# Two-layer graph kernel: plain experts in single blocks of 128 rows, two tiles together at the start of the wide projection, the result stored in three parts

## Chip, cores and metric

One core of one Trainium2 chip. The metric is the device time of one execution in microseconds (us). Three runs of the kernel before gave 3218.08, 3218.8 and 3221.08 us, median 3218.8.

## What is computed

1250 nodes with 768 features go through two layers, in fp32. Each layer adds a graph part and an attention part to x, and then a layer of experts. The parts that the change touches:

```python
# layer 0, plain experts: 8 experts, 2 chosen per node
scores = xn @ router_w.T + router_b;  top_probs, ids = top_k(softmax(scores), 2)
x = x + sum_k w_k * (xn @ expert_w[ids_k].T + expert_b[ids_k])
# layer 1, second graph convolution, its projection
h2 = h1 @ W2                      # h1: 1250 x 2048, W2: 2048 x 768
# layer 1, gated experts: 16 experts, 2 chosen per node; then the result x is returned
```

The 2500 (node, expert) rows of layer 0 go to the eight experts as 314, 443, 218, 319, 302, 286, 299 and 319 rows: this follows from the reference and its inputs and depends on nothing else. Every expert has a weight of 768 x 768 fp32.

## The kernel before

A constant P is 128 (partitions), NT is 125 (nodes in a tile), TILES is 10, FC is 6 (chunks of 128 features), D is 768, HALF is 384. The kernel is a row of stages, one after the other; within a stage every engine has its own program and they meet at semaphores. Each fp32 matrix product is made of three passes on TensorE (`three_passes`, L1193 to 1197): both operands are split in a rounded high part, written by ScalarE, and the low rest, written by VectorE, and high*high, high*low and low*high are summed.

**Router and scatter.** `router_stage` (L909) counts the rows of every expert and gives each expert whole groups of `size` rows: 256 (`GROUP`) for the plain experts, 128 for the gated ones. `scatter_stage` writes the rows to their slots in a DRAM buffer. `NG0` is the greatest number of groups, `more_quads` the number of turns of the loop beyond the first and the last.

**Plain experts, `block_stage` (L1221 to 1382), called "e0".** A group is two blocks of 128 rows with one weight. A turn is four blocks, thus two groups, and turns are whole: 8 turns, 16 groups and 32 blocks are run (the rows above fill 15 groups of 256). SyncE's queue loads the block's rows (L1274, 384 KB, waits until the block two before is transposed) and, when a group opens, the weight of the next group in two parts of 1152 KB (L1268, L1270; each waits until that buffer's old content is split, buffers alternate by group). TensorE (L1283 to 1313) transposes the next block's rows with six instructions and then does 36 matmuls for this block: 6 chunks x 2 halves x 3 passes. ScalarE's order in a block's step is: high part of the next rows (L1326), one high part of a weight (L1316 when a group opens, L1321 otherwise), the result out of PSUM (L1333) and its store of 384 KB (L1336). VectorE takes the low parts: L1368 for rows, L1358 and L1363 for weights.

**Gated experts, `gated_block_stage` (L1404), "e1".** Here blocks are single: 28 blocks, and each loads its own weight, in three parts of 768 KB (L1461), beside 384 KB of rows in and 384 KB of rows out. The class `Single` numbers its blocks. The change does not touch this stage.

**Wide projection, `project_wide_stage` (L2718 to 2808).** 10 tiles of 125 nodes, 16 chunks of 128 input features, two halves of the 768 outputs (the second with two further columns). A tile of h1 (1000 KB) goes through one buffer; its high (ScalarE, L2778) and low part (VectorE, L2799) have two buffers. The weight's 16 chunks (384 KB each, L2744) go through two buffers and are split (L2783, L2805) into arrays that hold all 16. SyncE's order: tile 0, the 16 chunks, tiles 1 to 9. TensorE's order: tile by tile, half by half, 16 chunks x 3 passes; in the first half of tile 0 it waits for each chunk's split. ScalarE's order: tile 0 high, 16 chunks high, tile 1 high, then per tile the two results out of PSUM (L2789, L2790) and the high part of the tile two further on.

**Combine and store.** `combine_stage` (L1144) gathers each node's two expert rows with indirect DMAs of POOL (L1158, four buffers), weighs and adds them (VectorE, L1171, L1173), transposes them on TensorE (L1188) and adds them to x (L1167, twice per tile). It is called "c0" after the plain experts and "c1" at the end. Then `store_stage` (L2907) writes the whole result with one DMA of 3750 KB (L2912).

Of the kernel before, what the change touches and what calls it, by code (L numbers as in the profile page):

```python
# [34 lines left out]
GROUP = 2 * P  # L35
NG0 = (2 * T // GROUP + 8 + 1) // 2 * 2
NG1 = (2 * T // P + 16 + 1) // 2 * 2
SLOTS = max(NG0 * GROUP, NG1 * P)
# [49 lines left out]
def tile_cols(t):  # L88
    return slice(t * NT, (t + 1) * NT)
# [819 lines left out]
def router_stage(k, name, E, rw_dram, rb_dram, renormalise, comb_dram, NG, size):  # L909
# [9 lines left out]
    with ExitStack() as ctx:  # L919
# [25 lines left out]
        with nc.Block(no_gpsimd_drain=True) as block:  # L945
# [11 lines left out]
            def _(pool):  # L957
# [6 lines left out]
                nc.gpsimd.iota(thr[:], [[size, TILES]], base=0, channel_multiplier=0,  # L964
# [36 lines left out]
            def _(dve):  # L1001
# [59 lines left out]
                ch.then(nc.vector.tensor_scalar(nblk[:], start[:, 0:E], float(size), None, ALU.mult))  # L1061
# [82 lines left out]
def combine_stage(k, name, rows_dram):  # L1144
# [4 lines left out]
    with ExitStack() as ctx:  # L1149
        y = k.sb(f"{name}_y", [NT, 4, 2, D], ctx=ctx)  # L1150
        with nc.Block() as block:  # L1151
            @block.gpsimd
# [47 lines left out]
class Block:  # L1200


    def __init__(self, i, m, end=False):
        self.i, self.m = i, m
        self.j, self.x = 4 * i + m, m % 2
        self.g, self.w = 2 * i + m // 2, m // 2
        self.opens = m % 2 == 0
        self.first = isinstance(i, int) and i == 0 and m == 0
        self.last, self.last_group = end and m == 3, end and m >= 2

    def next(self):
        return Block(self.i, self.m + 1) if self.m < 3 else Block(self.i + 1, 0)

    def before(self):
        return Block(self.i, self.m - 1) if self.m > 0 else Block(self.i - 1, 3)

    def next_group(self):
        return Block(self.i, 2) if self.w == 0 else Block(self.i + 1, 0)


def block_stage(k, name, NG, E, w_dram, rows_dram):  # L1221

    nc, ps = k.nc, k.ps
    WC = FC * D
    W1 = WC // 2  # L1230
    s = {n: k.sem(f"{name}_{n}") for n in (
        "x_turned", "x_high", "x_split", "w_high", "w_split", "v_high", "v_split", "y_done", "y_out")}
    used = s["y_done"]
    xl, wl, vl, st = ([k.sem(f"{name}_{n}{h}") for h in range(2)] for n in ("x_in", "w_in", "v_in", "stored"))
    with ExitStack() as ctx:
        w = k.sb(f"{name}_w", [P, 2, WC], ctx=ctx)
        whi = k.sb(f"{name}_wh", [P, 2, WC], F32R, ctx=ctx)
        wlo = k.sb(f"{name}_wl", [P, 2, WC], F32R, ctx=ctx)
        x = k.sb(f"{name}_x", [P, 2, D], ctx=ctx)
        xhi = k.sb(f"{name}_xh", [P, 2, FC, P], F32R, ctx=ctx)  # L1240
        xlo = k.sb(f"{name}_xl", [P, 2, FC, P], F32R, ctx=ctx)
        y = k.sb(f"{name}_y", [P, 2, D], ctx=ctx)

        def run(eng, step):


            more = eng.value_load(k.more_quads[0:1, 0:1], min_val=0, max_val=NG // 2 - 2)
            for m in range(4):
                step(Block(0, m))
            with eng.Fori(1, more + 1) as i:  # L1250
                for m in range(4):
                    step(Block(i, m))
            for m in range(4):
                step(Block(more + 1, m, end=True))
            return Block(more + 1, 3)

        def ge(eng, sem, value):

            if not isinstance(value, int) or value > 0:
                eng.wait_ge(sem, value)  # L1260

        with nc.Block(no_gpsimd_drain=True) as block:
            @block.sync
            def _(sp):
# [7 lines left out]
                def step(b):  # L1272
                    ge(sp, s["x_turned"], b.j - 1)
                    sp.dma_start(x[:, b.x, :], rows_dram[bass.ds(b.j * P, P), :]).then_inc(xl[b.x], 16)  # L1274
                    if b.opens and not b.last_group:
                        weights_in(b.next_group())
# [1784 lines left out]
```

## Time and profile before

| | us |
|---|---|
| median of three runs | 3218.8 |
| profiled execution, its time | 3212.79 |
| its span, first to last instruction | 3211.0 |
| TensorE matmul busy (share of the span) | 2711.8 (84%) |
| VectorE busy | 1607.7 (50%) |
| ScalarE busy | 860.9 (27%) |

Times in the trace are counted from the start of the span. A share of the whole span says little here, since stages with different limits follow each other; stages are read from stretches of the span. "Granted clock" is TensorE's clock as a share of its full 2.4 GHz (0.50 is 1.2 GHz). "DMA share" is the mean busy share of the 16 DMA engines (1.0 is full). The busy time of a matmul in the rows is from its start to its modelled end and overlaps the next one; how fast they follow is the number of instructions by the length of a stretch.

### The profile page before, as it was taken

Reading aid. Unit: us, or ns where it says so; the run is one execution under the profiler, and the core shown is the slowest. Engines: PE = TensorE matmul, PEld = TensorE weight load, DVE = VectorE, ACT = ScalarE, POOL = GpSimd, SP = SyncE. Lnnn points to the kernel's source line nnn. Section 1 sums busy time; section 2 is a strip of 40 time slices with the busy share of each in tenths; the row PEclk is TensorE's granted clock in tenths of the full one; section 3 lists DMA queues with packets and bytes.
Section 4 is the critical chain, followed back from the end, with each engine's and each line's share of the span. In section 5 each row is a group of like instructions: output and inputs, shape, how many; then the busy total and the mean of one; then the engine's idle time right before and its main releaser. Section 6 shows DMA issues by size and latency. Waiting matters only on the chain. (4 is left out here: it accounts for less than half of the span.)

```text
span 3211.0 us, 32772 instructions
## 1 busy us (share of the span) xinstructions
PE 2711.8 (84%) x11979; PEld 2084.8 (65%) x11979; DVE 1607.7 (50%) x2462; ACT 860.9 (27%) x1208; POOL 258.2 (8%) x251
## 2 busy tenths in 40 slices
PE   4996988899669967999889969999697796893994
PEld 4994554497559956966687745555597354763883
DVE  4347976533335545122236348887212735313995
ACT  3100012021125513211122234443211301213881
POOL 0000000000210030000000023332000310002003
PEclk9998998999569978998799989999698896896996
DMA  5300004320178832100113252210423000108996
GB/s 162 127 21 8 8 24 152 112 85 1 42 255 283 273 126 80 35 15 14 49 57 117 79 128 62 60 38 30 133 65 89 3 0 1 59 7 291 418 418 205
DMA packets 116972, 331.45 MB, mean 103 GB/s; under 512 B 43524, under 2 KB 53405, under 8 KB 110101
## 3 DMA queue, kind: packets, MB, share of 16 engines
q1 hardware_dynamic: 79380, 251.02, 23.0%
q10 hardware_dynamic: 19552, 48.00, 4.0%
q0 software_dynamic: 17920, 30.81, 3.6%
q8 instruction: 78, 1.28, 0.2%
q14 instruction: 42, 0.34, 0.0%
HBM read 242.09 MB, written 87.61 MB: 103 GB/s over the span
## 5 line engine op out<-in xcount | busy, mean ns | idle before, releaser
L2309 PE MATMUL ps<-g_p,g_h 125*128 125x418 f32 x960 | 341.0, 515 | 25.8 <-DVE g_p L2407 25.8
L2309 PEld LDWEIGHTS ps<-g_p,g_h 125*128 125x128 f32 x960 | 182.5, 190 | 182.1 <-issue 182.0
L1196 PE MATMUL ps<-e_wh,e_xh 128*128 128x384 f32 (+1 forms) x552 | 200.1, 362 | 0.0
L1196 PE MATMUL ps<-e_wl,e_xh 128*128 128x384 f32 (+1 forms) x552 | 195.0, 353 | 0.0
L1196 PE MATMUL ps<-e_wh,e_xl 128*128 128x384 f32 (+1 forms) x552 | 194.9, 353 | 0.0
L1588 DVE TENSOR_TENSOR e_wl<-e_w,e_wh 128x1536 fp32r<-128x1536 f32 x84 | 145.0, 1752 | 12.1 <-ACT e_wh L1537 12.1
L2546 PE MATMUL ps<-g_p,normed 125*128 125x418 f32 x360 | 130.0, 523 | 17.4 <-DVE g_p L2659 17.4
L1196 PE MATMUL ps<-w_hi,h_hi 128*125 128x384 f32 (+1 forms) x320 | 114.3, 357 | 34.5 <-DVE w_lo L2805 34.5
L2400 DVE SCALAR_TENSOR_TENSOR ps<-g_rows,g_logits,normed 125x418 f32<-125x418 f32 x120 | 127.1, 1068 | 22.6 <-ACT normed L2330 10.5
L559 PE MATMUL ps<-hot_src,hot_dst 125*125 125x418 f16 x588 | 125.1, 367 | 3.6 <-DVE hot_dst L503 3.6
L708 PE MATMUL ps<-counts,x 125*128 125x418 f32 x360 | 127.2, 515 | 0.0
L1537 ACT ACTIVATE e_wh<-e_w 128x1536 fp32r<-128x1536 f32 x84 | 122.0, 1488 | 13.4 <-DMA e_w<-in_L_experts 13.4
L2546 PEld LDWEIGHTS ps<-g_p,normed 125*128 125x128 f32 x360 | 69.4, 193 | 77.5 <-issue 77.5
L2380 POOL TENSOR_TENSOR normed<-normed,g_p 125x418 f32<-125x418 f32 x108 | 109.7, 1015 | 122.6 <-DVE g_p L2407 119.2
L502 DVE TENSOR_SCALAR hot_src<-index_row,edge_float 125x1254 f16<-125x1254 f16 x196 | 106.5, 543 | 25.1 <-PE ps L552 23.7
L1196 PE MATMUL ps<-attT_lo,la_hi 128*125 128x384 f32 x360 | 103.7, 342 | 12.9 <-DVE attT_lo L342 12.3
L1196 PE MATMUL ps<-w_lo,h_hi 128*125 128x384 f32 (+1 forms) x320 | 111.8, 349 | 0.0
L1196 PE MATMUL ps<-w_hi,h_lo 128*125 128x384 f32 (+1 forms) x320 | 111.7, 349 | 0.0
L1196 PEld LDWEIGHTS ps<-e_wh,e_xl 128*128 128x128 f32 x552 | 104.3, 189 | 7.0
L559 PEld LDWEIGHTS ps<-hot_src,hot_dst 125*125 125x125 f16 x588 | 71.3, 142 | 57.6 <-DVE hot_dst L503 43.1
L1196 PEld LDWEIGHTS ps<-e_wh,e_xh 128*128 128x128 f32 x552 | 104.6, 190 | 5.8
L1196 PEld LDWEIGHTS ps<-e_wl,e_xh 128*128 128x128 f32 x552 | 104.6, 189 | 5.8
(455 smaller groups left out, 5837.3 us busy)
## 6 DMA issues: line engine op xcount, KB each, us to landing
e_w<-in_L_experts SPq DMA_DIRECT2D x84, 768.0 KB, 10.6
e_w<-in_L_experts SPq DMA_DIRECT2D x32, 1152.0 KB, 6.3
e_x<-expert_rows SPq DMA_DIRECT2D x60, 384.0 KB, 7.6
expert_rows<-e_y ACTq DMA_DIRECT2D x60, 384.0 KB, 7.0
expert_rows<-la_zeros ACTq DMA_DIRECT2D x9, 1536.0 KB, 14.5
wa_w<-in_L_W SPq DMA_DIRECT2D x16, 768.0 KB, 4.7
h<-normed SPq DMA_DIRECT2D x48, 209.0 KB, 1.9
h_tile<-h SPq DMA_DIRECT2D x10, 1000.0 KB, 5.6
```

Source lines behind the costliest of these rows:

```text
L502: nc.vector.tensor_scalar(hs[:, u, :], idx[:], ef[:, 0, bass.ds(e, 1)], None, ALU.is_equal)
L559: mm = nc.tensor.matmul(ps[0:NT, b + c, 0:CW], hd[:, u, :], hs[:, u, cols(c)], start=False, stop=False, skip_group_check=True)
L708: mm = nc.tensor.matmul(ps[:, 3 * (f % 2) + c, 0:CW], k.x_node[:, t, P * f:P * f + P], k.counts[:, t, cols(c)], start=(t == 0), stop=(t == ...
L1196: mm = nc.tensor.matmul(out, lhs[a], rhs[b], start=(start and m == 0), stop=(stop and m == 2))
L1537: nc.scalar.activation(whi[:, b.x, part], w[:, b.x, part], ACT.Copy).then_inc(s[n + "_high"], 1)
L1588: nc.vector.tensor_tensor(wlo[:, b.x, part], w[:, b.x, part], whi[:, b.x, part].bitcast(F32), ALU.subtract)\
L2309: mm = nc.tensor.matmul(ps[:, f, 0:CW], h_sb[:, i % 2, t, P * f:P * f + P], pr[:, n % 2, t, :], start=(t == 0), stop=(t == TILES - 1))
L2380: nc.gpsimd.tensor_tensor(sm[:, n % 2, :], sm[:, n % 2, :], pr[:, n % 2, t, :], ALU.add)\
L2400: nc.vector.scalar_tensor_tensor(out=t1(m), in0=rows[0:NT, i, 0, cols(c)], scalar=k.al[:, t, i:i + 1], in1=t2[:, m % 2, :], op0=ALU.add, o ...
L2546: mm = nc.tensor.matmul(ps[:, f, 0:CW], h_sb[:, t, P * f:P * f + P], pr[:, n % 2, t, :], start=(t == 0), stop=(t == TILES - 1))
```

## The change

1. **Plain experts.** Groups of 128 rows: `router_stage` loses the argument `size` (it is P for both), `NG0` goes from 18 to 28 (SLOTS stays 4608). `block_stage` is rewritten with `Single`: a turn is two blocks, each block loads its own weight in two parts of 1152 KB. SyncE's step loads rows, part a and part v of the block two further on; ScalarE and VectorE split both parts of the next block in every step; everything has two buffers, as before.
2. **Wide projection.** A third buffer for the weight's chunks; tile 1 is loaded after three chunks; ScalarE and VectorE take tile 1's high and low part after two chunks; TensorE does tiles 0 and 1 together, chunk by chunk (per chunk 2 tiles x 2 halves x 3 passes), then tiles 2 to 9 as before.
3. **Store.** `store_stage` is gone; in `combine_stage` "c1" SyncE stores tiles 0 to 3, 4 to 7 and 8 to 9 when each set has been added.

The class `Block` is removed and `Single` moves up unchanged. The diff, cut:

```diff
-GROUP = 2 * P
-NG0 = (2 * T // GROUP + 8 + 1) // 2 * 2
+NG0 = (2 * T // P + 8 + 1) // 2 * 2
...
+            @block.sync
+            def _(sp):
+                if out_dram is not None:
+                    for a, b in ((0, 4), (4, 8), (8, TILES)):
+                        sp.wait_ge(added, 2 * b)
+                        sp.dma_start(out_dram[:, :, NT * a:NT * b], k.xT[:, :, NT * a:NT * b]).then_inc(stored, 16)
+                    sp.wait_ge(stored, 48)
...
+                def x_in(b):
                     ge(sp, s["x_turned"], b.j - 1)
                     sp.dma_start(x[:, b.x, :], rows_dram[bass.ds(b.j * P, P), :]).then_inc(xl[b.x], 16)
-                    if b.opens and not b.last_group:
-                        weights_in(b.next_group())
+                def part_in(b, n):
+                    part, landed = PART[n]
+                    e = sp.value_load(k.group_expert[0:1, bass.ds(b.j, 1)], min_val=0, max_val=E - 1)
+                    ge(sp, s[n + "_split"], b.j - 1)
+                    sp.dma_start(w[:, b.x, part], w_dram[bass.ds(e, 1), :, part].rearrange("e p n -> (e p) n")).then_inc(landed[b.x], 16)
+                def all_in(b):
+                    x_in(b)
+                    part_in(b, "a")
+                    part_in(b, "v")
+                def step(b):
+                    if not b.end:
+                        all_in(b.second())
+                for m in range(2):
+                    all_in(Single(0, m))
...
                 def product(b):
                     pe.wait_ge(s["x_split"], b.j + 1)
-                    if b.opens:
-                        pe.wait_ge(s["w_split"], b.g + 1)
                     ge(pe, s["y_out"], b.j - 1)
                     for f in range(FC):
-                        if D * f == W1 and b.opens:
-                            pe.wait_ge(s["v_split"], b.g + 1)
+                        if f == 0:
+                            pe.wait_ge(s["a_split"], b.j + 1)
+                        if D * f == WA:
+                            pe.wait_ge(s["v_split"], b.j + 1)
...
+                def high(b, n):
+                    part, landed = PART[n]
+                    act.wait_ge(landed[b.x], 16 * (b.i + 1))
+                    ge(act, s["y_done"], b.j - 1)
+                    nc.scalar.activation(whi[:, b.x, part], w[:, b.x, part], ACT.Copy).then_inc(s[n + "_high"], 1)
...
                     if not b.last:
                         x_high(b.next())
-                    if b.opens and not b.last_group:
-                        weights_high(b.next_group())
-                    if not b.opens and not b.last_group:
-                        rest_high(b.next_group())
+                        high(b.next(), "a")
+                        high(b.next(), "v")
                     y_out(b)
...
+    RW = 3
...
                 tile_in(0)
-                for i in range(KC):
-                    if i >= 2:
-                        sp.wait_ge(w_split, i - 1)
-                    sp.dma_start(w[:, i % 2], w_dram[:, i, :]).then_inc(w_in[i % 2], 16)
-                for t in range(1, TILES):
+                for i in range(RW):
+                    weights_in(i)
+                tile_in(1)
+                for i in range(RW, KC):
+                    weights_in(i)
+                for t in range(2, TILES):
                     tile_in(t)
...
+                pe.wait_ge(a_split, 1)
+                for c in range(KC):
+                    pe.wait_ge(w_split, c + 1)
+                    for t in range(2):
+                        if c == 0:
+                            pe.wait_ge(h_split, t + 1)
+                        for h in range(2):
+                            mm = product(t, h, c)
+                            if c == KC - 1:
+                                mm.then_inc(done, 1)
+                for t in range(2, TILES):
                     pe.wait_ge(h_split, t + 1)
                     for h in range(2):
+                        pe.wait_ge(out, 2 * t + h - 3)
                         for c in range(KC):
+                            mm = product(t, h, c)
                         mm.then_inc(done, 1)
...
                 for i in range(KC):
-                    act.wait_ge(w_in[i % 2], 16 * (i // 2 + 1))
-                    nc.scalar.activation(whi[:, i, 0:D], w[:, i % 2], ACT.Copy).then_inc(w_high, 1)
-                tile_high(1)
+                    act.wait_ge(w_in[i % RW], 16 * (i // RW + 1))
+                    nc.scalar.activation(whi[:, i, 0:D], w[:, i % RW], ACT.Copy).then_inc(w_high, 1)
+                    if i == 1:
+                        tile_high(1)
...
-        combine_stage(k, "c1", rows)
-        store_stage(k, k.xT, out_f)
+        combine_stage(k, "c1", rows, out_f)
```

## Rows read from the trace of the kernel before

**Rows 1.** The page's 40 slices of the span: GB/s that the DMA moved.

```profile
GB/s 162 127 21 8 8 24 152 112 85 1 42 255 283 273 126 80 35 15 14 49 57 117 79 128 62 60 38 30 133 65 89 3 0 1 59 7 291 418 418 205
```

**Rows 2.** Busy time by stretch: length, busy us (instructions), clock, DMA share, GB/s.

```profile
936.70:1102.30 165.60, 165.60 (x1009) 164.83 (x1008) 83.94 (x48) 87.50 (x72) 0.00 (x0) 1.00 0.83 285
2955.20:3126.00 170.80, 167.09 (x875) 144.99 (x874) 162.62 (x162) 143.88 (x161) 0.00 (x0) 1.00 1.02 418
919.00:928.00 9.00, 1.54 (x6) 1.15 (x6) 2.71 (x2) 4.61 (x3) 0.00 (x0) 0.50 1.00 416
```

**Rows 3.** Groups, plain expert stage: line, engine, tiles, count, busy us, mean ns.

```profile
L1316 ACT ACTIVATE e_wh<-e_w 128x2304 fp32r<-128x2304 f32 x16 | 34.0, 2124 | 0.0
L1358 DVE TENSOR_TENSOR e_wl<-e_w,e_wh 128x2304 fp32r<-128x2304 f32 x16 | 40.9, 2558 | 16.6 <-ACT e_wh L1316 16.6
L1368 DVE TENSOR_TENSOR e_xl<-ps,e_xh 128x768 fp32r<-128x768 f32 x32 | 30.6, 958 | 97.6 <-ACT e_xh L1326 97.6
```

**Rows 4.** DMA issues: tiles, queue, count, KB each, median us to landing.

```profile
e_w<-in_L_experts SPq DMA_DIRECT2D x32, 1152.0 KB, 6.3
e_x<-expert_rows SPq DMA_DIRECT2D x60, 384.0 KB, 7.6
expert_rows<-e_y ACTq DMA_DIRECT2D x60, 384.0 KB, 7.0
h_tile<-h SPq DMA_DIRECT2D x10, 1000.0 KB, 5.6
out_y<-x SPq DMA_DIRECT2D x1, 3750.0 KB, 10.8
```

**Rows 5.** Timeline of the plain expert stage, its first and last steps.

```profile
912.07 0.40 SPq L1268 DMA_DIRECT2D e_w<-in_L_experts  x1
921.81 1.54 PE L1286 MATMUL ps<-ident,e_x 128*128 128x128 f32 x6 [25.49 <-DMA e_x<-expert_rows]
929.55 0.67 PE L1196 MATMUL ps<-e_wh,e_xh 128*128 128x384 f32 x1
...
1100.19 2.56 DVE L1358 TENSOR_TENSOR e_wl<-e_w,e_wh 128x2304 fp32r<-128x2304 f32 x1 [1.06 <-ACT e_wh L1316]
...
1102.89 0.42 PE L1196 MATMUL ps<-e_wh,e_xh 128*128 128x384 f32 x1
...
1150.15 0.81 ACT L1333 ACTIVATE e_y<-ps 128x768 f32<-128x768 f32 x1 [5.35 <-PE ps L1196]
```

**Rows 6.** Timeline of the second expert stage, SP queue.

```profile
3058.03 4.45 SPq L1461 DMA_DIRECT2D e_w<-in_L_experts  x3
...
3126.01 10.08 SPq L1461 DMA_DIRECT2D e_w<-in_L_experts  x3
```

**Rows 7.** Busy time by stretch, wide projection: waiting stretch, then one warm tile.

```profile
2260.00:2299.00 39.00, 19.46 (x46) 12.34 (x46) 14.88 (x16) 11.80 (x14) 0.00 (x0) 0.50 0.58 163
2310.30:2327.20 16.90, 16.90 (x98) 16.90 (x97) 2.24 (x1) 2.82 (x4) 0.00 (x0) 1.00 0.24 62
```

**Rows 8.** Timeline of the wide projection: tile 0, last wait, full clock, tile 2.

```profile
2257.48 2.24 DVE L2799 TENSOR_TENSOR h_lo<-h_tile,h_hi 128x2000 fp32r<-128x2000 f32 x1 [7.07 <-ACT h_hi L2778]
...
2298.99 0.68 PE L1196 MATMUL ps<-w_hi,h_hi 128*125 128x384 f32 x1 [1.65 <-DVE w_lo L2805]
...
2303.59 0.34 PE L1196 MATMUL ps<-w_hi,h_lo 128*125 128x386 f32 x1
...
2310.79 1.89 ACT L2778 ACTIVATE h_hi<-h_tile 128x2000 fp32r<-128x2000 f32 x1
```

**Rows 9.** Timeline of the kernel's end: adds of tiles 3 and 7, the store.

```profile
3181.93 1.00 DVE L1167 TENSOR_TENSOR x<-x,ps 128x375 f32<-128x375 f32 x2
...
3194.59 0.99 DVE L1167 TENSOR_TENSOR x<-x,ps 128x375 f32<-128x375 f32 x2
...
3199.65 0.41 SPq L2912 DMA_DIRECT2D out_y<-x  x1
```

**Rows 10.** Busy time by stretch, gathers of the last combine.

```profile
3182.00:3187.00 5.00, 3.02 (x12) 2.24 (x12) 4.05 (x8) 0.00 (x0) 3.63 (x3) 0.50 0.85 254
```

More of the change, by code:

```diff
@@ L34 @@
 EPS = 1e-5
-GROUP = 2 * P
-NG0 = (2 * T // GROUP + 8 + 1) // 2 * 2
+NG0 = (2 * T // P + 8 + 1) // 2 * 2
 NG1 = (2 * T // P + 16 + 1) // 2 * 2
-SLOTS = max(NG0 * GROUP, NG1 * P)
+SLOTS = NG1 * P
 BIG = -1.0e30
@@ L906, in _, with router_stage @@
                 roots(2)
-def router_stage(k, name, E, rw_dram, rb_dram, renormalise, comb_dram, NG, size):
+def router_stage(k, name, E, rw_dram, rb_dram, renormalise, comb_dram, NG):
     nc, ps = k.nc, k.ps
@@ L963, in _ @@
                 pool.wait_ge(consts, 2)
-                nc.gpsimd.iota(thr[:], [[size, TILES]], base=0, channel_multiplier=0,
+                nc.gpsimd.iota(thr[:], [[P, TILES]], base=0, channel_multiplier=0,
                                allow_small_or_imprecise_dtypes=True).then_inc(consts, 1)
@@ L1060, in _ @@
                                                 start[0:1, 1:E + 1].unsqueeze(1).broadcast_to([1, NG, E]), ALU.is_ge))
-                ch.then(nc.vector.tensor_scalar(nblk[:], start[:, 0:E], float(size), None, ALU.mult))
+                ch.then(nc.vector.tensor_scalar(nblk[:], start[:, 0:E], float(P), None, ALU.mult))
                 ch.step(nc.vector.tensor_reduce(bex[:], past[:], AX_X, ALU.add))
@@ L1141, in _, with combine_stage @@
                 pool.wait_ge(sent, 16 * 2 * TILES)
-def combine_stage(k, name, rows_dram):
+def combine_stage(k, name, rows_dram, out_dram=None):
     nc, ps = k.nc, k.ps
@@ L1197, in three_passes @@
     return mm
[L1200 to L1218, printed above, removed]
@@ L2724, in project_wide_stage @@
     w_high, w_split, h_high, h_split = (k.sem(n) for n in ("w2_high", "w2_split", "h1_high", "h1_split"))
-    w_in, h_in = [k.sem(f"w2_in{h}") for h in range(2)], k.sem("h1_in")
+    w_in, h_in = [k.sem(f"w2_in{h}") for h in range(RW)], k.sem("h1_in")
     with ExitStack() as ctx:
-        w = k.sb("w2_w", [P, 2, D], ctx=ctx)
+        w = k.sb("w2_w", [P, RW, D], ctx=ctx)
         whi = k.sb("w2_hi", [P, KC, D + 2], F32R, ctx=ctx)
@@ L2804, in _ @@
                     dve.wait_ge(w_high, i + 1)
-                    nc.vector.tensor_tensor(wlo[:, i, 0:D], w[:, i % 2], whi[:, i, 0:D].bitcast(F32),
+                    nc.vector.tensor_tensor(wlo[:, i, 0:D], w[:, i % RW], whi[:, i, 0:D].bitcast(F32),
                                             ALU.subtract).then_inc(w_split, 1)
-                for t in range(1, TILES):
+                    if i == 1:
+                        tile_low(1)
+                for t in range(2, TILES):
                     tile_low(t)
@@ L2904, in _ @@
                     nc.vector.tensor_tensor(k.xT[:, o, cols(c)], ps[:, 4 + y % 4, 0:CW], k.xT[:, o, cols(c)], ALU.add).then_inc(y_out, 1)
-def store_stage(k, src, out_dram):
-    stored = k.sem("y_stored")
-    with k.nc.Block(no_gpsimd_drain=True) as block:
-        @block.sync
-        def _(sp):
-            sp.dma_start(out_dram, src[:, :, 0:T]).then_inc(stored, 16)
-            sp.wait_ge(stored, 16)
 def program(nc, a, out):
```

258 lines of the change are left out of this document (118 added, 140 removed).

## The prediction, made before the change was run

> **What bounds the kernel now.** I read the page's slices first, to see where the DMA is full and where it rests; then the stages that the change touches, by their stretches, their instructions in order of time and their DMA issues. The slices show it near 280 GB/s in the plain experts (slices 12 to 14) and at 418 in the gated ones (slices 38 and 39) [rows 1]: two stages of one kind with different limits. In the middle of the plain experts TensorE is busy all the time at full clock, 1009 instructions in 165.6 us, while the DMA share is 0.83 [rows 2]. A block is 42 instructions, so 42 x 165.6 / 1009 = **6.89 us, set by TensorE**. The gated stage is the other case: DMA share 1.02 at 418 GB/s, with gaps on TensorE [rows 2]. It moves per block what the plain stage will move after the change (2304 KB of weights, 384 KB of rows in, 384 KB out), and its loads repeat every (3126.01 - 3058.03) / 9 = 7.55 us [rows 6].
>
> **Part 1, plain experts.** Blocks: 32 are run now (32 low parts of rows [rows 3]). In groups of 128 the eight experts need 3, 4, 2, 3, 3, 3, 3 and 3 blocks, 24, an even number, so no block is idle. No count is close to a multiple of 128 (256 less 218 is the nearest from below), so this doesn't hang on rounding. TensorE loses 8 x 6.89 = 55 us of work. Weight loads grow from 16 to 24, and that decides: 3072 KB a block is 3.146 MB, at 418 GB/s **7.53 us a block, more than TensorE's 6.89**. The limit changes from TensorE to DMA.
>
> The stage's end by the DMA: 24 x 2688 KB in, and some 22 stores of 384 KB [rows 4] that go before the last weight lands, are 66.1 + 8.6 = 74.7 MB, 178.7 us at 418. The first transfer needs some 3.2 us more: rows of block 0 now land behind 2.75 MB (6.6 us) and are met 9.7 us after the first issue, 921.81 - 912.07 [rows 5]. So the last part lands at 912.07 + 3.2 + 178.7 = 1094.0. Behind it are its high part 2.12, low part 2.56 [rows 3], the second half of the product (18 of the 42 instructions of 6.89 us, 3.0) and 0.4 of hand-over: the last result is taken out at 1102.1 instead of 1150.15 [rows 5]. **-48.0 us.** The first product starts earlier too (rows of block 1 land behind 3.15 MB, at 912.07 + 3.2 + 7.5 = 922.8, instead of behind 5.5 MB; 924.4 against 929.55 [rows 5]), but with the DMA as the limit that isn't added again.
>
> What else is in the loop: ScalarE now splits both parts in each step, 2 x 2.12 and two moves of 0.81, 5.9; VectorE 2 x 2.56 + 0.96 = 6.1 [rows 3, 5]. Both are below 7.5. The high part waits for the result of the block before the current one, and behind it stands the current block's result. Now the low part of the first weight part ends at 1100.19 + 2.56 = 1102.75, just before the first matmul that could use it, 1102.89 [rows 5]; with such a part in every step there is no slack at 6.89 us, but some 0.6 at 7.5. A buffer is refilled as soon as its low part is done, some 9 us before ScalarE wants the new content (a product of 36 matmuls, some 6 us, and ScalarE's two moves with their hand-overs), and the four part buffers keep the queue filled as the gated stage's do. Bounds of the term: TensorE's 6.89 a block would give 13 us more gain, but asks for 457 GB/s, which no row shows; 7.8 a block, if waits and transfers mesh badly, gives 7 less. The router's block tables grow from 18 to 28 entries in a few tiny instructions: nothing. Scatter and gathers keep their numbers.
>
> **Part 2, wide projection.** Now tile 0's first half goes at the pace of the chunks: 16 low parts of weights in 39 us, 2.44 us each, TensorE half idle at clock 0.50 [rows 7]; the rest of tiles 0 and 1 lasts from 2299 to 2327.2. After: tile 0's low part is done at 2259.7 [rows 8]; only then may tile 1 use the h1 buffer, which is behind the three first chunks on SyncE's queue. It takes 5.6 us to land [rows 4], 1.9 for the high and 2.24 for the low part [rows 8]: 2269.7. TensorE waits there in chunk 0 with 186 of its 192 matmuls to go. Chunks come with two buffers every 2.44, with three every 1.63 us, and TensorE needs 12 x 0.176 = 2.1 for one (a tile of 96 in 16.9 us [rows 7]), so from 2269.7 it never waits. The last wait at 2298.99 was followed by 14 matmuls in 4.6 us before the clock was full at 2303.59 [rows 8]; taken again: 4.6 + 172 x 0.176 = 34.9, end 2304.6. Then comes a new stall: tile 2's high part stands on ScalarE behind the results of tile 0, which now come only at the end. Now its high part starts at 2310.79 and its low part ends 4.6 us after tile 0's end at 2310.3 [rows 7, 8]; tile 0 will end 6 matmuls before tile 1, so TensorE waits until 2304.6 - 1.0 + 4.6 = 2308.2, against 2327.2 now. **-19.0 us.** Tile 3 waits for nothing: its load has tile 2's 16.9 us. Bounds: the clock may fall in that stall (14 matmuls at half, +2.3) and a chunk may be late in the slow start (+3); two less if the clock rises sooner.
>
> Here row and rule part. At 0.50, TensorE's clock in the waiting stretch is the lower level, 1.2 GHz [rows 7]. The Trainium skill (TensorE: Matmul & The Clock Gate, Why this matters for your kernels) advises to do all chunks of the contraction before a DMA wait, for otherwise the clock falls again with each chunk; the change does the reverse, and by that rule the gain of this part would be gone. The trace shows such a fall only where TensorE waited in each chunk; I take that it won't wait.
>
> **Part 3, the store.** Now: issued at 3199.65 [rows 9], lands 10.8 later [rows 4], of which 3.84 MB at 418 are 9.2 and 1.6 are fixed. After: the second part (1.54 MB, 5.3 us) goes at 3195.6, when tile 7 is added, and lands at 3200.9; the third (0.77 MB, 1.8 + 1.6) goes at 3199.65 and lands at 3203.1: -7.4. Against it stands the first part, sent at 3182.9 [rows 9] into gathers with DMA share 0.85 [rows 10]: its 3.7 us of transfer delay the gathers by 0 to 3.7, taken at 2 since a part of that share is free. **-5.4 us**, between -7.4 and -2.5 (short rows may cost the last part 1: tiles of h1 in 500-byte rows take 5.6 us where the size asks for 4.1 [rows 4]).
>
> **Sum.** 48.0 + 19.0 + 5.4 = 72.4. The profiled execution took 3212.8, so 3140.4; the runs' median stands 6.0 above the profiled one, so **3146 us** for the median.
>
> **Rivals.** *B, the DMA does not reach 418 in the new stage.* Its share of 0.83 goes with 285 GB/s now, so full might be 343 [rows 2]. Then 74.7 MB take 217.8 us, 39 more: 3185. Against it: 416 GB/s at the stage's start, with the very same parts, and 418 in the gated stage [rows 2]; the low rate comes from bursts with pauses. The Trainium skill (DMA: Bandwidth & Descriptors, Where 436 GB/s comes from) says that HBM to SBUF is held at about 358 GB/s; an estimate from that page would make the stage 30 us longer than mine, and the trace disagrees, with 418 over 170 us.
>
> *C, TensorE stays at 1.2 GHz in the two tiles.* 186 x 0.329 = 61.2 us, end 2330.9, tile 2 at 2334.5: 7.3 later than now instead of 19.0 earlier. Total -46: 3173. For it: the waiting stretch is at 0.50 throughout. Against it: from 2298.99 without a wait it rose in 4.6 us [rows 8].
>
> *D, slower than before.* The mixed traffic (weights, rows in, rows out) holds at the 285 GB/s that the plain stage shows in its middle [rows 2]: 74.7 MB take 262.1 us, 83.4 more, so 3230. It decides from below 74.7 / (178.7 + 72.4) = 297 GB/s. Against it is what speaks against B, and stronger.
>
> *E, the blocks don't become 24.* The counts leave no room for it.
>
> **Chances.** Forecast 0.81, C 0.08, B 0.06, D 0.04, E and an exact balance 0.01. The forecast's own range is 3136 to 3161 (experts -5 and +7, projection -2 and +5, store -2 and +3); to hold C as well the range is 3134 to 3173. A difference of 0.2% (6.4 us) is about what a measurement of this kernel can tell from none. Faster 0.95, same 0.01, slower 0.04.
>
> **What would show it.** In the plain experts: 24 low parts of rows, DMA share 1.0 at 418 GB/s, 7.5 us a block, clock 1.00 with gaps of some 0.6 us a block on TensorE, first load to last result 190 us instead of 238. In the projection: a wait of some 7 us after the first 6 matmuls, none until chunk 15 is done, full clock soon after 2274 (counted as before), then a stall of 3.6. At the end: three stores, the last landing 3.5 us after the last add. A DMA share of 1.0 at clearly under 400 GB/s would prove me wrong in part 1, the clock at 0.50 past a few us of unbroken work in part 2.

## The result, and the profile after

| | before | after |
|---|---|---|
| median of four runs each, us | 3218.44 (3213.45 to 3221.08) | 3144.87 (3140.32 to 3146.63) |
| profiled execution, its time, us | 3212.79 | 3143.14 |
| its span, us | 3211.0 | 3141.3 |
| TensorE matmul busy, us | 2711.8 | 2653.1 |
| VectorE busy, us | 1607.7 | 1639.6 |
| ScalarE busy, us | 860.9 | 881.9 |

The ratio is 0.9776, with a 95% interval of 0.9757 to 0.9795: faster, and 1.1 us from the forecast of 3146. The page of the changed kernel, its GB/s by slice and the groups and DMA issues that answer to [rows 1, 3, 4]:

```profile
GB/s 154 142 21 9 8 20 139 111 110 1 2 258 420 378 104 86 32 14 14 70 62 110 74 133 55 66 33 30 149 66 80 1 0 4 58 14 296 418 418 222
...
L1363 DVE TENSOR_TENSOR e_wl<-e_w,e_wh 128x2304 fp32r<-128x2304 f32 x48 | 122.6, 2559 | 35.5 <-ACT e_wh L1327 35.4
...
L1327 ACT ACTIVATE e_wh<-e_w 128x2304 fp32r<-128x2304 f32 x48 | 102.1, 2131 | 21.7 <-DMA e_w<-in_L_experts 20.4
...
e_w<-in_L_experts SPq DMA_DIRECT2D x48, 1152.0 KB, 9.9
e_x<-expert_rows SPq DMA_DIRECT2D x52, 384.0 KB, 11.1
expert_rows<-e_y ACTq DMA_DIRECT2D x52, 384.0 KB, 7.0
```

Slice 13 is at 420 GB/s where it was at 283: the plain experts now look like the gated ones. There are 48 weight parts, so 24 blocks. ScalarE now waits for weights (20.4 us) where it waited for nothing (0.0 at L1316 [rows 3]); that is the new bound at work.

**Where the time went.** The borders of the stages are the first transfer of the plain experts, the first gather of c0, the first load of an h1 tile and the first gather of c1. In time order, the kernel before (its first border, 912.07, is in [rows 5]):

```profile
1154.84 1.24 POOL L1158 DMA_INDIRECT c_y<-expert_rows,slot  x1 [261.02 <-ACTq L1151]
...
2249.95 0.38 SPq L2739 DMA_DIRECT2D h_tile<-h  x1
...
3158.43 1.24 POOL L1158 DMA_INDIRECT c_y<-expert_rows,slot  x1 [245.40 <-ACTq L1151]
```

and the changed kernel, where the row at 2259.37 is tile 2's first matmul (before, it came at 2327.2 [rows 7]) and the last one is the store:

```profile
909.41 0.36 SPq L1271 DMA_DIRECT2D e_x<-expert_rows  x1
...
1104.72 1.24 POOL L1167 DMA_INDIRECT c_y<-expert_rows,slot  x1 [211.08 <-ACTq L1152]
...
2201.55 0.38 SPq L2719 DMA_DIRECT2D h_tile<-h  x1
...
2259.37 0.68 PE L1205 MATMUL ps<-w_hi,h_hi 128*125 128x384 f32 x1 [3.62 <-DVE h_lo L2791]
...
3092.48 1.24 POOL L1167 DMA_INDIRECT c_y<-expert_rows,slot  x1 [244.69 <-ACTq L1152]
...
3116.55 20.16 SPq L1158 DMA_DIRECT2D out_y<-x  x3
```

| stretch | before | after | difference | predicted |
|---|---|---|---|---|
| start to first transfer of the plain experts | 912.07 | 909.41 | -2.7 | 0 |
| to c0's first gather (part 1) | 242.77 | 195.31 | **-47.5** | -48.0 |
| to the first load of an h1 tile | 1095.11 | 1096.83 | +1.7 | 0 |
| to tile 2's first matmul (part 2) | 77.25 | 57.82 | **-19.4** | -19.0 |
| to c1's first gather | 831.23 | 833.11 | +1.9 | 0 |
| to the end of the span (part 3) | 52.57 | 48.82 | **-3.8** | -5.4 |

The differences add up to -69.7, that of the spans. The first two stretches that the change did not touch moved by -2.7 and +1.7 us. That is the scatter of one execution: the first border lay between 908.85 and 916.82 in the other runs of this study, whose code ahead of it does the same work, and the stretch from c0's first gather to the first h1 load lasted 1092.9 to 1097.3 us in the twelve traces. The +1.9 behind tile 2's first matmul is another thing: 1.5 us of it belong to part 2, as its rows show below.

**Part 1** in the busy time by stretch of the changed kernel (the middle of the stage, then the cold stretch and the two tiles of part 2):

```profile
940.00:1060.00 120.00, 115.60 (x685) 110.91 (x684) 97.39 (x50) 93.41 (x66) 0.00 (x0) 1.00 1.02 419
...
2212.00:2221.00 9.00, 2.26 (x6) 1.77 (x6) 3.32 (x4) 4.07 (x4) 0.00 (x0) 0.50 0.67 201
2221.10:2256.50 35.40, 34.62 (x186) 34.29 (x186) 13.09 (x14) 11.60 (x15) 0.00 (x0) 0.95 0.52 152
```

At 419 GB/s and a DMA share of 1.02 the first row is that of the gated stage [rows 2], with gaps on TensorE (115.60 of 120.00 busy) and full clock. The block's pace stands on SyncE's queue, and the end of the stage on ScalarE:

```profile
1004.33 3.29 SPq L1277 DMA_DIRECT2D e_w<-in_L_experts  x2
1008.19 0.34 SPq L1271 DMA_DIRECT2D e_x<-expert_rows  x1
1011.76 3.30 SPq L1277 DMA_DIRECT2D e_w<-in_L_experts  x2
...
1091.38 2.13 ACT L1327 ACTIVATE e_wh<-e_w 128x2304 fp32r<-128x2304 f32 x1 [0.63 <-DMA e_w<-in_L_experts]
...
1100.04 0.81 ACT L1339 ACTIVATE e_y<-ps 128x768 f32<-128x768 f32 x1 [5.83 <-PE ps L1205]
```

A block every 7.43 us (7.53 forecast); the last weight part is there at 1091.38, 182.0 after the first transfer (181.9 forecast); the last result is taken out 190.6 after it (190.0 forecast).

**Part 2** on TensorE of the changed kernel: the end of the cold stretch and the rise of the clock.

```profile
2212.38 0.65 PE L1205 MATMUL ps<-w_hi,h_hi 128*125 128x384 f32 x1 [15.75 <-DVE w_lo L2797]
...
2221.13 0.68 PE L1205 MATMUL ps<-w_hi,h_hi 128*125 128x384 f32 x1 [6.49 <-DVE h_lo L2791]
...
2224.75 0.34 PE L1205 MATMUL ps<-w_hi,h_lo 128*125 128x386 f32 x1
```

Six matmuls, then a wait of 6.49 us for tile 1's low part (some 7 forecast), the full clock 3.6 us after it, no wait until the stall of 3.62 before tile 2 (3.6 forecast; the row at 2259.37 above). From 2221.13 to that stall, which begins at 2255.75 (2259.37 - 3.62), the 186 matmuls took 34.6 us (34.9 forecast).

The stall costs more than its own length. The first stretch of tile 2 in the changed kernel:

```profile
2259.40:2264.00 4.60, 4.60 (x19) 4.60 (x20) 0.00 (x0) 0.00 (x0) 0.00 (x0) 0.70 0.83 220
```

The clock was 1.00 before the stall and only 0.70 in the 4.6 us behind it: tile 2's first matmul took 0.68 us and the next ones 0.52, as in the cold stretch, until 2262.3. Before the change tile 2 began at full clock [rows 7]. What that costs is read where tile 2 ends, which ScalarE's next high part (that of tile 4) shows, in the kernel before and then in the changed one:

```profile
2344.62 1.89 ACT L2778 ACTIVATE h_hi<-h_tile 128x2000 fp32r<-128x2000 f32 x1
```

```profile
2278.28 1.89 ACT L2769 ACTIVATE h_hi<-h_tile 128x2000 fp32r<-128x2000 f32 x1
```

From tile 2's start to this point 17.4 us before and 18.9 after; from the first h1 load to it 94.7 before and 76.7 after. So part 2 is worth 17.9 us by the end of tile 2, not 19.4.

**Part 3.** In the chain of work that ended last, the changed kernel has one long gather near the end; the kernel before had none. (The view shows only the gathers that stand in that chain.) After:

```profile
3097.07 7.80 DMA c_y<-expert_rows,slot
...
3119.07 10.90 DMA c_y<-expert_rows,slot
```

The same view of the kernel before:

```profile
3159.97 7.38 DMA c_y<-expert_rows,slot
...
3172.77 7.55 DMA c_y<-expert_rows,slot
...
3185.51 7.47 DMA c_y<-expert_rows,slot
```

The first store goes out at 3116.55 and the gather issued at 3119.07 takes 10.90 us instead of 7.5. The other runs bear this out: the five that also store behind tile 3 each have one such gather in their chain, of 10.6 to 13.0 us, and the five that don't have none above 8.1. So the last add, which ends at 3136.31 (3134.07 + 2.24), comes 43.8 us after the first gather; before it was 40.95. The last part lands 4.6 us after its issue (DMA issues of the changed kernel):

```profile
out_y<-x SPq DMA_DIRECT2D x2, 1500.0 KB, 9.5
...
out_y<-x SPq DMA_DIRECT2D x1, 750.0 KB, 4.6
```

The last adds on VectorE's timeline:

```profile
3134.07 2.24 DVE L1176 TENSOR_TENSOR x<-x,ps 128x375 f32<-128x375 f32 x4
```

### The profile page after: what moved, and what is told of

It is laid out like the page before. It is cut to its first block and busy times, and to the rows that moved or that the text cites. A ratio compares the mean times of both kernels' runs of the same rounds, so it can differ in the third digit from the quotient of the medians.

```text
span 3141.3 us, 32212 instructions
## 1 busy us (share of the span) xinstructions
PE 2653.1 (84%) x11643; PEld 2027.9 (65%) x11643; DVE 1639.6 (52%) x2470; ACT 881.9 (28%) x1208; POOL 258.6 (8%) x251
## 5 line engine op out<-in xcount | busy, mean ns | idle before, releaser
L2288 PEld LDWEIGHTS ps<-g_p,g_h 125*128 125x128 f32 x960 | 182.6, 190 | 182.0 <-issue 182.0
L1205 PE MATMUL ps<-e_wh,e_xh 128*128 128x384 f32 (+1 forms) x456 | 168.3, 369 | 0.4 <-DVE e_wl L1363 0.4
L1205 PE MATMUL ps<-e_wh,e_xl 128*128 128x384 f32 (+1 forms) x456 | 163.6, 359 | 0.0
L1205 PE MATMUL ps<-e_wl,e_xh 128*128 128x384 f32 (+1 forms) x456 | 163.5, 359 | 0.0
L2525 PE MATMUL ps<-g_p,normed 125*128 125x418 f32 x360 | 130.2, 523 | 17.4 <-DVE g_p L2638 17.4
L1363 DVE TENSOR_TENSOR e_wl<-e_w,e_wh 128x2304 fp32r<-128x2304 f32 x48 | 122.6, 2559 | 35.5 <-ACT e_wh L1327 35.4
L1327 ACT ACTIVATE e_wh<-e_w 128x2304 fp32r<-128x2304 f32 x48 | 102.1, 2131 | 21.7 <-DMA e_w<-in_L_experts 20.4
L707 PEld LDWEIGHTS ps<-counts,x 125*128 125x128 f32 x360 | 68.5, 191 | 58.4 <-issue 58.4
## 6 DMA issues: line engine op xcount, KB each, us to landing
e_x<-expert_rows SPq DMA_DIRECT2D x52, 384.0 KB, 11.1
```

What stands on the lines that cost most here:

```text
L707: mm = nc.tensor.matmul(ps[:, 3 * (f % 2) + c, 0:CW], k.x_node[:, t, P * f:P * f + P], k.counts[:, t, cols(c)], start=(t == 0), stop=(t == ...
L1205: mm = nc.tensor.matmul(out, lhs[a], rhs[b], start=(start and m == 0), stop=(stop and m == 2))
L1327: nc.scalar.activation(whi[:, b.x, part], w[:, b.x, part], ACT.Copy).then_inc(s[n + "_high"], 1)
L1363: nc.vector.tensor_tensor(wlo[:, b.x, part], w[:, b.x, part], whi[:, b.x, part].bitcast(F32), ALU.subtract)\
L2288: mm = nc.tensor.matmul(ps[:, f, 0:CW], h_sb[:, i % 2, t, P * f:P * f + P], pr[:, n % 2, t, :], start=(t == 0), stop=(t == TILES - 1))
L2525: mm = nc.tensor.matmul(ps[:, f, 0:CW], h_sb[:, t, P * f:P * f + P], pr[:, n % 2, t, :], start=(t == 0), stop=(t == TILES - 1))
```

## The experiments

The theory is the prediction's own: part 1 is worth 48 because the DMA, and no longer TensorE, sets the pace; part 2 is worth 19 because TensorE no longer waits chunk by chunk at half clock; part 3 is worth little. The rivals to be told apart were: that TensorE, or the hand-over of buffers, still sets the new pace in the experts; that the third chunk buffer and not the order makes the gain in the projection; that the store costs as much as it saves.

### Each part alone

`experts_only` is the kernel before with part 1 alone:

```diff
-GROUP = 2 * P
-NG0 = (2 * T // GROUP + 8 + 1) // 2 * 2
+NG0 = (2 * T // P + 8 + 1) // 2 * 2
...
+                def all_in(b):
+                    x_in(b)
+                    part_in(b, "a")
+                    part_in(b, "v")
```

> The kernel before with part 1 alone (single blocks in the plain experts). My theory: this part carries most of the gain, 24 blocks held by the DMA at 7.4 to 7.5 us; from the first load of the stage to the first gather behind it 195 us (242.8 before), the whole 48 to 50 us faster than before, ratio 0.985. Rival: parts 2 and 3 act on the same limit (the DMA or the clock) as part 1, so that alone it brings clearly more or less than in the changed kernel, by over 5 us.

Measured: 3172.39 us, ratio 0.9856 (0.9835 to 0.9877), 44.5 us less than the kernel before in the same session (3216.88). First transfer 916.82, first gather of c0 1110.79: 194.0 us against 242.8. The eight traces with whole single blocks read 193.5 to 195.3 here, the three with groups of 256 rows 242.4 to 242.9.

`wide_only` is the kernel before with part 2 alone:

```diff
+    RW = 3
...
                 tile_in(0)
-                for i in range(KC):
-                    if i >= 2:
-                        sp.wait_ge(w_split, i - 1)
-                    sp.dma_start(w[:, i % 2], w_dram[:, i, :]).then_inc(w_in[i % 2], 16)
-                for t in range(1, TILES):
+                for i in range(RW):
+                    weights_in(i)
+                tile_in(1)
+                for i in range(RW, KC):
+                    weights_in(i)
+                for t in range(2, TILES):
```

> The kernel before with part 2 alone (two tiles together in the wide projection). My theory: from the first load of a tile to tile 2's low part 57.8 us as in the changed kernel against 77.3 before, the whole 19 us faster, ratio 0.994. Rival: the two tiles were helped by something that part 1 left behind; then the stage takes another time here than 57.8.

Measured: 3203.57 us, ratio 0.9953 (0.9938 to 0.9969). First h1 load 2250.50, tile 2's first matmul 2310.46: 60.0 us against 77.25, a gain of 17.3, where 57.8 was expected. It is 2.1 us less than in the full change: TensorE's wait for tile 1 was 7.85 us here and 6.49 there. That is scatter and not a help from part 1: `more_transposes` below, which has part 1, reads 60.0 too, with a wait of 7.71.

`store_only` is the kernel before with part 3 alone:

```diff
+                    for a, b in ((0, 4), (4, 8), (8, TILES)):
+                        sp.wait_ge(added, 2 * b)
+                        sp.dma_start(out_dram[:, :, NT * a:NT * b], k.xT[:, :, NT * a:NT * b]).then_inc(stored, 16)
```

> The kernel before with part 3 alone (store in three parts). My theory: from the first gather of the last combine to the end 48.8 us instead of 52.6, with the last add some 3 us later than before since the first part's transfer pushes the gathers; the whole 3.8 us faster, which is below what three rounds can tell (ratio 0.999). Rival: the delay of the gathers in the changed kernel was chance; then the last add comes 41 us after the first gather as before, and 7 us are gained.

Measured: 3214.59 us, ratio 0.9989 (0.9977 to 1.0001), which can't be told from no change. From c1's first gather to the last add 45.4 us (41.0 before), to the end 50.45 (52.57; expected 48.8): of what the early parts save, 4.4 us come back as later adds, and 2.1 are left in this trace. The rival, that the gathers are not delayed, falls.

The medians of the three stand 44.5, 13.3 and 2.3 us below that of the kernel before in the same session (3216.88), 60 together, against 73.6 for the whole change. The half widths of the four intervals are 6.8, 5.0, 3.9 and 6.1 us, 11 as the root of their squares, so the gap of 13.5 is a little outside scatter. The stage readings do not show it: -48.8, -17.3 and -2.1 alone, 68.2 together, against -47.5, -19.4 and -3.8 in the whole change, 70.7. Each of the three differs by 1.3 to 2.1 us, no more than that reading scatters from trace to trace. So no part is shown to need another; where the rest of the gap of the medians comes from stays open.

### What sets the pace in the plain experts

`half_v` takes DMA work away: from the third block on, only half of the second weight part is loaded. The rest of that buffer keeps older weights, so its result is that of mixed weights.

```diff
+                    if n == "v" and not (isinstance(b.i, int) and b.i == 0):
+                        part = slice(WA, WA + WA // 2)
```

> The changed kernel, but from the third plain block on the second weight part is loaded only by half (576 KB less a block), so those rows of the result use old weights. My theory, the DMA sets the pace of 7.43 us: 2496 KB a block need 6.1 us at 418 GB/s, TensorE takes over at 6.9, the stage becomes 22 x 0.5 = 11 us shorter, DMA share falls below 0.95. Rival, the loop over ScalarE and VectorE (result out, rows, first part high and low, product) sets 7.43: the pace stays within 0.1 us.

Busy time of its stretch in the middle of the stage:

```profile
940.00:1060.00 120.00, 120.00 (x729) 119.19 (x728) 102.47 (x52) 98.56 (x70) 0.00 (x0) 1.00 0.99 367
```

First transfer to first gather took 184.7 us (915.73 to 1100.43) instead of 195.3 (193.5 to 195.3 in the traces with whole weights), as expected. A block took 6.92 us ((1047.18 - 977.98) / 10 on SyncE's queue), with TensorE busy all the time: the pace of the kernel before, 6.89. The DMA share did not fall below 0.95 as expected; it is 0.99, at 367 GB/s. The rival falls: with less to load, the same loop over ScalarE and VectorE runs at 6.92 us, so it was not what set 7.43. The whole kernel ran in 3124.9 us, which says nothing about the stage: with other values the router fills fewer blocks of the gated stage (78 weight parts, 26 blocks, instead of 84 and 28).

`more_transposes` gives TensorE more work and leaves the DMA alone: nine transposes in a block instead of six.

```diff
-                    for f in range(FC):
+                    for f in (0, 1, 2) + tuple(range(FC)):
```

> The changed kernel with three more transposes per plain block (the first three of the six done twice, 0.125 us each, 24 x 0.375 = 9 us of TensorE work). My theory, the DMA sets 7.43 us a block and TensorE has 0.5 us to spare: first load to first gather stays at 195 us within 1.5. Rival, TensorE or a chain through it sets the pace: 9 us longer.

```profile
940.00:1060.00 120.00, 120.00 (x737) 117.49 (x736) 97.18 (x50) 93.22 (x65) 0.00 (x0) 1.00 1.02 422
```

Measured: 3143.78 us, ratio 0.9786 (0.9764 to 0.9808). First transfer to first gather 193.8 us (909.09 to 1102.92), not longer than 195.3. TensorE's gaps are filled, the DMA is at 422 GB/s, and the blocks come as before, two in the 14.74 us from 1002.60 to 1017.34 on SyncE's queue. Less DMA work shortened the stage by 9 to 11 us, more TensorE work did not lengthen it: the bound is the DMA.

### Order or third buffer

`two_chunk_buffers` keeps the new order of the projection with the old number of buffers (tile 1's load then stands behind two chunks instead of three):

```diff
-    RW = 3
+    RW = 2
```

> The changed kernel with two instead of three buffers for the chunks of the wide weight. Chunks then come every 2.4 to 2.5 us, TensorE needs 2.1 for one at full clock. My theory: in the unbroken first chunks the clock rises and then short waits of 0.4 a chunk follow, too short to lose it; tile 2 starts 62 us after the first load instead of 57.8. Rival (waits in each chunk take the clock down): 192 matmuls at 0.33, tile 2 starts over 75 us after it.

TensorE's last waits in that stage:

```profile
2250.67 0.44 PE L1205 MATMUL ps<-w_hi,h_hi 128*125 128x384 f32 x1 [0.77 <-DVE w_lo L2797]
...
2255.79 0.44 PE L1205 MATMUL ps<-w_hi,h_hi 128*125 128x384 f32 x1 [0.61 <-DVE w_lo L2797]
...
2261.80 0.44 PE L1205 MATMUL ps<-w_hi,h_hi 128*125 128x384 f32 x1 [3.62 <-DVE h_lo L2791]
```

Measured: 3147.67 us, ratio 0.9791 (0.9769 to 0.9812). First h1 load (2201.84) to tile 2's first matmul 60.0 us (62 expected), with three buffers 57.8. So the order is worth at least 17 of the 19.4 us and the third buffer some 2 at most. The two waits in the last chunks, 1.4 us together, are what it takes away; but the six traces with three buffers and whole tiles read 57.7 to 60.0 in this stretch, so its gain can't be told from scatter here. Waits of 0.6 to 0.8 us in the last chunks did not bring the clock down: the matmuls behind them took 0.34 us again after one of 0.44. The stall of 3.6 us before tile 2 did, here as in the changed kernel (granted clock 0.63 in the 4.6 us behind it).

### Halves of a tile

`tile_halves` loads and splits each h1 tile in two halves of 8 chunks, so that tile 1's first half is ready sooner, and takes tile 2's first high half as soon as tiles 0 and 1 have done their first 8 chunks. The core of the edit (KH is 8):

```diff
+                    for v in range(2):
+                        if t >= 1:
+                            sp.wait_ge(h_split, 2 * t - 1 + v)
+                        sp.dma_start(h1[:, KH * v:KH * v + KH], h1_dram[KH * v:KH * v + KH, :, tile_cols(t)].rearrange("c p n -> p c n"))\
+                            .then_inc(h_in[v], 16)
...
+                            if c == KH - 1 and h == 1 and t == 1:
+                                mm.then_inc(mid, 1)
...
+                half_high(2, 0)
                 for t in range(TILES):
```

> The changed kernel with h1's tiles handled in halves of 8 chunks (load, high and low part), and tile 2's first half split while TensorE does chunks 8 to 15 of tiles 0 and 1. My theory: the wait of 6.5 us for tile 1 goes (its first half is ready some 7 us earlier) and the stall of 3 us before tile 2 too; tile 2 starts some 49 us after the first load instead of 57.8, the whole 9 us faster than the changed kernel (ratio to before 0.975). Rival, the chunks of the weight then come late and take the place of the wait: under 4 us gained.

Its timeline, with the first load and the only wait of TensorE behind the first six matmuls:

```profile
2201.07 1.00 SPq L2721 DMA_DIRECT2D h_tile<-h  x2
...
2214.11 0.69 PE L1205 MATMUL ps<-w_hi,h_hi 128*125 128x384 f32 x1 [1.97 <-DVE h_lo L2808]
```

The busy time of its stretch across the start of tile 2:

```profile
2222.00:2262.00 40.00, 40.00 (x229) 40.00 (x228) 14.45 (x15) 14.44 (x21) 0.00 (x0) 1.00 0.55 157
```

Measured: 3131.79 us (3127.34 to 3141.63), ratio 0.9747 (0.9724 to 0.977). The wait for tile 1 is 1.97 instead of 6.49 us and the stall before tile 2 is gone. Tile 2 starts at 2248.83, 47.8 us after the first load instead of 57.8, and at full clock, as the row shows. By the end of tile 2 this version is thus 11.4 us ahead of the changed kernel (65.3 us after the first load, read as above, instead of 76.7). By the medians it is 8 to 16 us ahead of the three versions of the changed kernel that ran in the same session without the halves (3139.86, 3143.78 and 3147.67). The interval of its ratio still meets that of the changed kernel, which ran in another session, so of the two the stage reading is the firmer. It beats the kernel before clearly.

### Where to cut the store

`store_in_two` (first below) stores tiles 0 to 7 and then 8 and 9; `store_late` cuts behind tiles 6 and 8:

```diff
-                    for a, b in ((0, 4), (4, 8), (8, TILES)):
+                    for a, b in ((0, 8), (8, TILES)):
...
-                    for a, b in ((0, 4), (4, 8), (8, TILES)):
+                    for a, b in ((0, 7), (7, 9), (9, TILES)):
```

> The changed kernel with the store in two parts, tiles 0 to 7 and 8 to 9, so that nothing is stored while gathers run. My theory: the last add comes 41 us after the first gather as before the change, not 44, but the first part (9 us) holds the last one up: first gather to end 48.9 us against 48.8, no difference. Rival, the gathers were not delayed by the store: 44 again, and the end 3 us later than in the changed kernel.

> The changed kernel with the store's three parts cut at tiles 7 and 9 instead of 4 and 8. My theory: the first part goes when nearly all gathers have landed, 34 us after the first gather, so the last add is delayed by under 1 us (41 to 42 after the first gather), and all of the store's 9.2 us of transfer are under way from then: first gather to end 45 to 46 us against 48.8. Rival: the transfer of 2.7 MB still meets the last gathers and the end comes at 48 to 49 as before.

| us from c1's first gather | last add ends | end of span |
|---|---|---|
| before | 41.0 | 52.57 |
| `experts_only` and `wide_only`, one store at the end as before | 40.9, 41.1 | 52.5, 52.7 |
| change, cuts at 4 and 8 | 43.8 | 48.8 |
| the five other runs with these cuts | 43.8 to 46.6 | 48.9 to 51.6 |
| `store_in_two`, cut at 8 | 40.8 | 49.2 |
| `store_late`, cuts at 7 and 9 | 42.1 | 49.6 |
| `halves_store_late`, cuts at 7 and 9 | 40.9 | 48.5 |

The five are `store_only`, `half_v`, `more_transposes`, `two_chunk_buffers` and `tile_halves`.

The DMA issues of `store_late` for the result:

```profile
out_y<-x SPq DMA_DIRECT2D x1, 2625.0 KB, 9.9
...
out_y<-x SPq DMA_DIRECT2D x1, 750.0 KB, 7.6
...
out_y<-x SPq DMA_DIRECT2D x1, 375.0 KB, 7.1
```

The busy time of its last two stretches:

```profile
3134.00:3140.00 6.00, 1.70 (x7) 1.12 (x6) 3.32 (x6) 0.00 (x0) 0.00 (x0) 0.50 1.02 384
3140.00:3145.00 5.00, 0.00 (x0) 0.00 (x0) 0.00 (x0) 0.00 (x0) 0.00 (x0) 0.50 0.62 166
```

In the last 5 us the DMA is filled to 0.62, with 166 GB/s. That is 0.83 MB, more than the last part (0.38 MB): the parts ahead of it are still landing, and the DMA is no longer full. Medians: 3139.86 (ratio 0.9768, 0.9749 to 0.9787) and 3146.85 (0.978, 0.9761 to 0.98). `store_in_two` leaves the gathers alone (6.9 to 7.4 us each in the chain, last add as before the change) and pays at the end, where 3000 KB are still under way: its last part needs 7.9 us to land instead of 4.6. `store_late` missed its expectation by 4 us: the big part can't go before tile 6 is added, which was 35.5 us after the first gather, and the 375 KB behind it wait for it. Wherever the cut lies, the end comes at 48.5 to 51.6 us, against 52.5 to 52.7 with one store; the bytes are paid either by the gathers or at the end. The six traces with cuts at 4 and 8 end at 49.9 us on average, so the -3.8 of the changed kernel's own trace is the best of six readings; against the mean of the three with one store (52.6) theirs is -2.7. Whether the other cuts, at 48.5 to 49.6 in three traces, are a little better can't be told from this scatter.

`halves_store_late` has both edits, tile halves and the cuts at 7 and 9.

> Tile halves and the store cut at tiles 7 and 9 together. My theory: they touch different stages and add up: 9.4 us from the projection and 3 from the end, some 12 us under the changed kernel, ratio to before 0.974 within 0.002. Rival: one of them was chance; then the sum is not under the tile halves alone (0.9747), and the end again takes 48.8 us from the first gather.

Measured: 3133.03 us, ratio 0.9744 (0.9729 to 0.9759): the same as `tile_halves` alone. The ratio is the expected one, but so is that of `tile_halves` alone: as the rival says, the cuts add nothing to it. c1's first gather to the end took 48.5 us; in the trace of `tile_halves` it took 51.6, yet the medians of the two don't differ. The halves make the gain; none is shown for the cuts.

## Why the prediction was right

**Part 1 held step by step.** 24 blocks; the limit went from TensorE to the DMA, at 419 GB/s instead of the assumed 418; 7.43 us a block instead of 7.53; 190.6 us from first load to last result instead of 190.0. What the prediction rested on, that a sister stage with the same bytes per block shows the rate, was right. That the changed kernel's own trace gives -47.5 against -48.0 is closer than the reading is: over all traces the gain is 47 to 49.4 us. `half_v` and `more_transposes` show the bound itself, which the profile after alone only suggests. Part 1's rough bounds, +13 and -7, were not touched.

**Part 2 held up to tile 2's start, and missed a cost behind it.** Its forecast put tile 2 at 2308.2, 58.25 us behind the first h1 load; it was 57.8. The 186 matmuls took 34.6 us (34.9 forecast) and the way to them 19.6 (19.75; the terms given for it add up to 2269.5 and not 2269.7, which changes nothing). `wide_only` shows that this reading scatters by 2 us. The clock that falls in the stall, "+2.3", stood only among the bounds; the sum had it at nothing. It did fall, in the changed kernel and in every other run that has the stall, and cost 1.5 us in the changed kernel (from tile 2's start to tile 4's high part 18.9 to 20.3 us in the seven traces with this stall, instead of 17.4). At the end of tile 2 the gain is 17.9 us in the changed kernel; over the traces it is 14.3 to 18.4, so the forecast -19.0 lies somewhat above what part 2 gives.

**Part 3 was the mis-sized term:** -5.4 forecast, -3.8 measured in the changed kernel's trace and -2.7 on average of the six with its cuts. The bounds were -7.4 and -2.5; three of the six lie outside, at -1.1 to -2.4. Two entries were too small. "Taken at 2" for the delay of the gathers measured 2.9 (3.9 on average of the six), since a gather took 10.9 us instead of 7.5. "1.8 + 1.6" for the last part, 3.4, measured 4.6; the prediction had named the 1 us more for short rows only as a bound. Whether short rows are the reason was not tested. For a user of the result part 3 is hardly there: alone it gave a ratio of 0.9989, with 1 in its interval.

**Small errors partly cancelled.** The sum for the profiled execution was 3140.4, measured 3143.14: 1.6 us of the difference are part 3, 0.1 are parts 1 and 2 up to tile 2's start, and 1.0 is what the stretches between them moved (1.5 for tile 2's low clock, the rest scatter). Against it, the 6.0 us put on top for the median did not come back: the median of the changed kernel stands 1.7 us above its profiled execution. The 1.1 us between forecast and median are thus luck; the method is not as fine as that.

**The rivals.** B (343 GB/s) and D (285 GB/s) fall with the 419 to 422 GB/s of the trace and of `more_transposes`. The figure of about 358 GB/s for HBM to SBUF, from the Trainium skill's page "DMA: Bandwidth & Descriptors" (Where 436 GB/s comes from), does not hold on this lone core: the trace has 419 GB/s over 120 us. C (1.2 GHz in the two tiles) falls with the clock of 0.95 over the stretch of 35.4 us that holds the 186 matmuls, and with `two_chunk_buffers`, where even short waits in the last chunks left it up. The rule weighed in the prediction, from the Trainium skill's page "TensorE: Matmul & The Clock Gate" (Why this matters for your kernels), is to do all chunks of the contraction before a DMA wait, since otherwise the clock falls with each chunk. The trace of the kernel before agrees: with a wait in each chunk the clock stayed at 0.50 [rows 7]. After the change its case did not arise: behind the first wait there was none up to the last chunk in the changed kernel, and none over 0.8 us with two buffers. Where TensorE did stand still for 3.6 us, before tile 2, the clock fell. E falls with the 48 weight parts.

**What stays open.** Why the median of before stood 6 us above its profiled execution and that of after 1.7 was not looked into. A second buffer for the h1 tiles, which would take the wait for tile 1 away without halves, was not tried.

## What to carry to other kernels

When a change takes work from the engine that bounds a stage and adds bytes, price it by bytes over the rate that a sister stage with the same mix reaches, and the engine's pace only as a check: here 55 us less TensorE work was worth 47.5, and the DMA set the difference. Here smaller groups paid until their weight traffic filled the DMA; past that point some more TensorE work was free (three transposes a block), and only fewer bytes helped. Where two items share one staging buffer, halves of an item can be worth more than another buffer for the weights (10 to 11 us against at most 2 here). When a reorder makes a new stall of TensorE, price the clock behind it too, and not only the stall. A store moved ahead into a stretch that the DMA already fills to 0.85 mostly moves the wait. And read a term of a few us from several traces before you call it measured: part 3 was worth 3.8 us in one and 1.1 in another.

## What the hardware showed that was not expected

- A DMA share near 1 is not a rate. `half_v` had 0.99 at 367 GB/s, the changed kernel 1.02 at 419, the kernel before 0.83 at 285 [rows 2]. Read the share together with GB/s; alone it would have called `half_v` DMA-bound, although TensorE had no gap in it. Why the share stayed so high there is open.
- A stall of 3.6 us between two unbroken stretches took TensorE's clock down: granted 1.00 before it and 0.70 in the 4.6 us behind it in the changed kernel, 0.50 to 0.64 behind it in the six other traces that have this stall. Waits of 0.61 and 0.77 us in `two_chunk_buffers` did not.
- The median time to landing of a weight part rose from 6.3 [rows 4] to 9.9 us, and that of rows (both expert stages together) from 7.6 to 11.1. The block's pace of 7.43 us is that of its bytes at 419 to 422 GB/s, so no cost beyond the bytes is seen; the loads go out two blocks ahead.
- What is still under way seems to set the time of a short transfer: 375 KB took 7.1 us behind 2625 and 750 KB (`store_late`), while 750 KB took 4.6 us in the changed kernel and 7.9 behind 3000 KB (`store_in_two`).
- Changed data can change the program's work: `half_v` lost two gated blocks and some 17 us in a stage that its edit doesn't touch (from c0's first gather to c1's 1970.9 us instead of 1987.8). An experiment that alters values is read from its own stage alone.
